# ScalarE copies the next context chunk behind its key evictions of step 3, and the queue turns the chunk's halves within and behind the pair of step 3

## The edit

ScalarE's copy of the next chunk's high half stood ahead of the two key evictions of step 3 and now stands behind them, ahead of the exponentials. In the queue the two transposes of the context stood in step 4, before each half of the probabilities of that step; now one stands between the two halves of step 3 and the other behind them. The load of the chunk after next stays in step 4.

```diff
@@ queue
             for i in range(NC):
                 for k in range(HP):
                     t = i * HP + k
-                    if i + 1 < NC and k == SPLIT_AT + 1:
+                    turn_hi(t)
+                    if i + 1 < NC and k == SPLIT_AT:
                         turn_ctx(i + 1, 0)
-                    turn_hi(t)
-                    if i + 1 < NC and k == SPLIT_AT + 1:
+                    turn_lo(t)
+                    if i + 1 < NC and k == SPLIT_AT:
                         turn_ctx(i + 1, 1)
-                    turn_lo(t)
                     if i + 2 < NC and k == SPLIT_AT + 1:
                         sp.dma_start(raw, ctx_chunks[i + 2]).then_inc(raw_loaded, 16)
@@ ScalarE
                     if k == 0 and not first and not last:
                         square(i + 1)
-                    if k == SPLIT_AT and not last:
-                        split_ctx(i + 1)
                     if keys and not (first and k == 0):
                         for half in range(2):
                             take_keys(i, k, half)
+                    if k == SPLIT_AT and not last:
+                        split_ctx(i + 1)
                     exps(i, k, par, 0)
                     exps(i, k, par, 1)
```

## The program it belongs to

```python
def _L0_xattn_ref(x, context, Wq, Wk, Wv, Wo):
    q = (x @ Wq).reshape(B, L, H, DH).transpose(0, 2, 1, 3)
    k = (context @ Wk).reshape(B, R, H, DH).transpose(0, 2, 1, 3)
    v = (context @ Wv).reshape(B, R, H, DH).transpose(0, 2, 1, 3)
    scores = jnp.einsum('bhld,bhrd->bhlr', q, k) * SCALE
    attn = jax.nn.softmax(scores, axis=-1)
    out = jnp.einsum('bhlr,bhrd->bhld', attn, v)
    return out.transpose(0, 2, 1, 3).reshape(B, L, INNER) @ Wo
x = x + _L0_xattn_ref(_layernorm(x, axis=-1), ctx_1024, ...)
```

## Where the time went without the edit

| what | value |
|---|---|
| time, median of 3 | 990.15 us (989.98 to 991.44) |
| the profiled execution: its own time, its span | 994.57 us, 992.8 us |
| TensorE matmul busy | 896.9 us (90%) |
| ScalarE, VectorE, GpSimd busy | 712.0, 634.8, 575.3 us |
| granted TensorE clock, mean | 0.964 |
| chain that ended last: TensorE, issue, GpSimd | 37%, 18%, 18% |
| DMA transposes of probabilities | 224, median 4.3 us from issue to landing |
| one context copy on ScalarE (13 of them) | 1.669 us |
| one key eviction on ScalarE | 0.544 us |
| scores of steps 2 to 7 of one chunk begin at | 417.19, 424.65, 433.24, 440.70, 447.00, 455.34 us |

### Profiler output for the unedited kernel

The page is one execution under the profiler, slowest core; times in us unless marked ns, Lnnn a source line. Parts: engine busy times, 40 slices in busy tenths (PEclk is TensorE's granted clock), DMA queues, the critical chain, the costliest instruction groups (busy, mean ns, idle before and its releaser), DMA issues.

```text
span 992.8 us, 24564 instructions
## 1 busy us (share of the span) xinstructions
PE 896.9 (90%) x9284; PEld 505.9 (51%) x9284; DVE 634.8 (64%) x1342; ACT 712.0 (72%) x975; POOL 575.3 (58%) x379
## 2 busy tenths in 40 slices
PE   5699999989999999999999999999999999965496
PEld 3244555545555555555555555555555555554333
DVE  6666766667667666766776667676667667633432
ACT  3586878877788787787778778787787877744231
POOL 2094675856758676684866759577486766550000
PEclk9799999999999999999999999999999999976599
DMA  7079799797997979979697896969879697889476
GB/s 243 1 130 186 156 167 197 131 199 138 181 195 136 202 147 196 183 138 186 118 204 113 167 155 125 198 108 195 138 123 204 113 173 137 160 187 402 168 293 221
DMA packets 497345, 169.14 MB, mean 170 GB/s; under 512 B 460881, under 2 KB 492386, under 8 KB 497250
## 3 DMA queue, kind: packets, MB, share of 16 engines
q1 hardware_dynamic: 497250, 167.70, 82.5%
HBM read 51.92 MB, written 0.13 MB: 52 GB/s over the span
## 4 chain that ended last, share of the span: by engine, by line
PE 37%; issue 18%; POOL 18%; SPq 8%; DMA 7%; ACT 7%; DVE 4%; POOLq 0%; DVEq 0%; ACTq 0%
PE pair L977 36%; POOL Pall L498 11%; DMA late_mem<-late_mem 6%; POOL late_mem L492 4%; ACT late_mem L577 4%; SPq L395 3%; SPq L390 2%; SPq L384 2%; POOL Oacc L502 1%; DMA late_mem<-in_L_ffn_w_dram 1%; ACT Vall L543 1%; POOL late_mem L489 1%; DVE columns L735 1%; POOL fall L486 1%; DMA late_mem<-in_ctx_dram 1%
## 5 line engine op out<-in xcount | busy, mean ns | idle before, releaser
L977 PE MATMUL pair<-late_mem 128*128 128x448 f16 (+1 forms) x2520 | 533.4, 367 | 31.6 <-DVE late_mem L756 11.5
L498 POOL TENSOR_TENSOR Pall<-late_mem,Pall 128x1792 f16<-128x1792 f32 x112 | 401.9, 3589 | 251.9 <-ACT Pall L607 126.1
L977 PEld LDWEIGHTS pair<-late_mem 128*128 128x128 f16 x2520 | 238.3, 99 | 310.8 <-issue 30.3
L761 DVE SCALAR_TENSOR_TENSOR Vall<-pair,Vall 128x512 f16<-128x512 f32 x196 | 128.9, 687 | 193.6 <-ACT Vall L543 193.6
L577 ACT ACTIVATE late_mem<-pair,negmax,columns 128x896 f32<-128x896 f32 x224 | 233.4, 1097 | 2.9 <-DVE negmax L815 2.8
L538 ACT ACTIVATE late_mem<-pair 128x448 f16<-128x448 f32 x222 | 119.4, 544 | 152.6 <-PE pair L977 152.5
L607 ACT CAST Pall<-late_mem 128x1792 f16<-128x1792 f32 x112 | 191.3, 1708 | 0.1
L977 PEld LDWEIGHTS pair<-Vall,late_mem 128*128 128x128 f16 x4704 | 157.5, 98 | 30.5 <-issue 5.3
L977 PE MATMUL pair<-late_mem,qT 64*128 64x448 f16 (+1 forms) x1392 | 153.8, 359 | 12.1 <-issue 5.7
L977 PE MATMUL pair<-Vall,late_mem 128*128 128x65 f16 (+1 forms) x4704 | 161.0, 193 | 3.6 <-issue 3.6
L807 DVE TENSOR_REDUCE pair<-pair 128x1 f32<-128x896 f32 x112 | 123.0, 1098 | 41.9 <-PE pair L977 41.9
(11 more groups left out here) (165 smaller groups left out, 384.4 us busy)
## 6 DMA issues: line engine op xcount, KB each, us to landing
late_mem<-in_L_ffn_w_dram SPq DMA_DIRECT2D x18, 1024.0 KB, 11.3
late_mem<-in_ctx_dram SPq DMA_DIRECT2D x14, 896.0 KB, 6.2
early<-in_L_ffn_w_dram SPq DMA_DIRECT2D x10, 1024.0 KB, 7.2
late_mem<-Pall SPq DMA_TRANSPOSE x224, 4.3
early<-in_L_xattn_Wk_dram SPq DMA_DIRECT2D x1, 1024.0 KB, 7.4
early<-in_L_xattn_Wq_dram SPq DMA_DIRECT2D x1, 1024.0 KB, 9.3
early<-in_L_xattn_Wv_dram SPq DMA_DIRECT2D x1, 1024.0 KB, 11.5
Wo_sb<-in_L_xattn_Wo_dram SPq DMA_DIRECT2D x1, 1024.0 KB
```

What stands on the lines that cost most here:

```text
L498: pool.tensor_tensor(P_part[b][1], P32[b], P_part[b][0], ALU.subtract).then_inc(plo_ready, 1)
L761: v.scalar_tensor_tensor(value_at(V_lo, half, j, DH), projected(at), KV_SCALE, value_at(V_hi, half, j, DH), ALU.mult, ALU.subtract).then_i ...
L977: return pe.matmul(out_, lhsT, rhs, start=start, stop=stop, skip_group_check=True)
```

## Timing with the edit

Faster: a run takes 1.4% less time than it did.

The changed kernel takes 976.75 us (median of 4 runs, 973.88 to 981.1) against 990.8 us before: a ratio of 0.986, 95% interval 0.983 to 0.989. The profiled execution took 977.7 us with a span of 975.9 us. Busy times hardly moved (TensorE 895.7 us, ScalarE 714.3, VectorE 631.6, GpSimd 575.0), and the matmuls are the same ones; what went is idle time of TensorE.

What follows compares the result with a forecast made beforehand. TensorE, 90% busy, was taken to bound the chunk. From 990 us, 11 (step 6) and 4 (step 3) come off, giving 975; with 1 us kept back the forecast is 976 us, range 970 to 985.

Steps and rivals of the forecast that it cites:

- the low context half would be issued about 3.2 us earlier: Step 6: its transpose takes the high half's place at 441.43, 3.2 us earlier, more than the longest wait of 2.2.
- this gives 11 us: Step 6: removing the wait of the next chunk's first keys for the low context half, 11.1 us in all, gives 11.
- of step 3's 1.1 us of excess only 0.3 would be won: Step 3: exponentials moved behind the copy hold the next scores, so about 0.3 us is kept, 4 us in 13 chunks.
- GpSimd isn't held up by the later copy: Step 3: GpSimd is busy with older work until 431.6, so the later copy does not delay it.
- the high context half ahead of step 3's low probabilities could push their weighing in step 5: Strongest counter-case: late landing delays step 5's weighing, exponentials hold step 4's scores over 1 us; 998 us; slower 0.06.
- The 1 us kept back for new waits: Whole kernel: 1 us added to the forecast time for waits that come up behind the removed ones.

## Afterwards

### Why the prediction was right

The change brought 14 us (990.8 to 976.75), where 976 had been forecast. The main cause is the wait for the low half of the next context chunk (each chunk is kept as a 16-bit high half and a low half, the difference), which TensorE first reads at the keys of step 6: 11.1 us of waiting in the kernel before, none after. With the queue's order alone changed the kernel took 978.95 us against 988.72, and step 6 fell from 8.33 to 7.47 us.

The mechanism in step 6 was forecast rightly. The number came out as close as it did partly by luck: three terms were off (step 6 gave 2.6 us more, step 3 gave 0.8 less, step 0 lost 3.1 where 1 was kept back for everything new), and they nearly cancel. Point by point:

- That the low context half would be issued about 3.2 us earlier and the step 6 wait would vanish: right. It was issued 2.45 us earlier relative to the scores of step 6, 0.7 less than said: the issue of the low probabilities ahead of it took 2.99 us instead of 2.60, and began 7.88 us ahead of those scores instead of 8.21. It was enough even so; no step 6 of the trace waits for it.
- That this gives 11 us: somewhat too small in this trace. Step 6 gave 13.6 us over all chunks. The sum was taken from the waits alone. In the first chunk the step lasted 11.40 us where 7.47 is normal; only 2.17 us of that was the wait, and the matmuls behind it ran with a granted clock of 0.55 to 0.60.
- That of step 3's 1.1 us of excess only 0.3 would be won, since the exponentials, now behind the copy, hold the next scores: right in size (8.57 to 8.17 us, of which step 4 took back 0.06), 3.2 us in all against the 4 predicted, but the reason was only half of it, and this is the step of the argument that failed. With the copy cut to a seventh the exponentials end 1.6 us before the next scores and the step still takes 8.18 us. A second chain, which the prediction missed, ends some 0.3 us later and sets the step: GpSimd scales the next chunk in step 1 for 4.8 us, forms the low probabilities of step 1 only after it, and these land just before their weighing in step 3. With the scaling cut to a seventh instead, the exponentials set step 3 at 7.89 us, and step 4 grew to 7.82 us, so that the two steps together took as long as in the changed kernel (15.71 and 15.70 us). With both cut step 3 took 7.46 us. The lines are below.
- That GpSimd isn't held up by the later copy: right. Its subtraction waited for the copy once, for 0.2 us.
- That the high context half ahead of step 3's low probabilities could push their weighing in step 5: it didn't. Step 5 is 6.30 us before and after. The 6.5 us of new waiting for probabilities belong to those of step 1, not 3, and arise because TensorE reaches them earlier.
- The 1 us kept back for new waits was too little in this trace: two chunks had a step 0 of 9.11 us instead of 7.47. It happened to cancel against step 6's larger gain.

The two chains of step 3 in the changed kernel, scores of step 3 at 415.75 us: the scaling, the low probabilities of step 1, their transpose, which lands where their weighing begins at 422.56, and the next scores behind that at 423.92. The exponentials end at 423.58 and would have let the scores begin some 0.3 us earlier.

```profile
409.83 4.80 POOL L489 TENSOR_SCALAR late_mem<-late_mem,columns 128x1792 f32<-128x1792 f32 x1
...
414.59 3.60 POOL L498 TENSOR_TENSOR Pall<-late_mem,Pall 128x1792 f16<-128x1792 f32 x1
...
418.21 1.53 SPq L395 DMA_TRANSPOSE late_mem<-Pall  x1
...
421.49 2.09 ACT L577 ACTIVATE late_mem<-pair,negmax,columns 128x896 f32<-128x896 f32 x2
...
422.56 1.43 PE L977 MATMUL pair<-Vall,late_mem 128*128 128x65 f16 x42 [0.53 <-DMA late_mem<-Pall]
...
423.92 1.31 PE L977 MATMUL pair<-late_mem,qT 64*128 64x448 f16 x12
```

The two parts aren't additive. The later copy without the new queue order saved 0.39 us in step 3 and lost 0.33 in step 6 and 0.05 in step 4, and the kernel was slower, 997.2 us against 988.72; part of that loss isn't explained. With the new queue order the same copy saves 0.34 us a chunk, worked out from the medians of the steps.

### What to carry to other kernels

In a queue that several producers share, look for a transfer whose data was ready long before its issue: here 9.4 us, found by setting the producer's end against the issue's begin. Part of it was a wait for another producer (2.4 us), more of it the issuing of the transfers ahead (1.5 to 2.6 us each). Time saved ahead of a chain that is set elsewhere is handed back at the next meeting point, so follow each saving to where the chains meet before adding it up. And where a step keeps an excess after its wait is removed, two chains may end together: shorten each alone and both at once.

### What the hardware showed that was not expected

- The clock falls after some short pauses of TensorE and not after others of the same size. In the first chunk of the kernel before TensorE paused 2.17 us ahead of the keys of step 6, and in the changed kernel at the end of the loop body 1.94 us; each time the granted clock then fell to its lower level, 1.2 GHz, for a few us:

```profile
86.12 6.72 PE L977 MATMUL pair<-late_mem 128*128 128x448 f16 x24 [2.17 <-DMA late_mem<-late_mem]
```

The windows of the changed kernel at the other place (window, TensorE and other engines busy, granted clock third from the end):

```profile
334.00:336.00 2.00, 1.76 (x13) 0.66 (x14) 0.15 (x1) 1.34 (x2) 2.00 (x1) 0.79 1.42 127
336.00:338.00 2.00, 2.00 (x7) 0.80 (x6) 1.97 (x3) 0.00 (x0) 1.57 (x2) 0.50 0.75 164
338.00:340.00 2.00, 2.00 (x10) 0.95 (x9) 1.00 (x3) 0.94 (x2) 0.19 (x1) 0.86 0.88 167
```

This made step 0 of that chunk 9.11 us instead of 7.47. Yet in the kernel before a pause of 2.40 us at a loop end left the clock at 1.00, as did one of 2.84 us in the kernel with the copy alone moved:

```profile
223.50 1.31 PE L977 MATMUL pair<-late_mem,qT 64*128 64x448 f16 x12 [2.40 <-issue]
```

- The last step of the loop body is longer than its 7.47 us, by 1.3 to 2.5 us before and 1.3 to 2.0 after, at each of the five returns to the loop's start. In two of the five cases of the changed kernel the clock fell behind it. The times of one kernel spread over several us and go with the mean granted clock: the four executions of the changed kernel took 973.88, 975.79, 977.7 and 981.1 us at 0.972, 0.970, 0.969 and 0.965. That the falls of the clock at these places make this spread is likely, but not shown.
